# A loop entered two steps earlier, the gate's end moved inside the last steps, and four inverses a row in the first attention

## The diff under test

The reciprocal of the four sums of a row is taken once per head instead of once per output column, and four matmuls with a spread operand replace one transpose. The hardware loop begins at i = 0 instead of i = 2; the waits that differed for the first steps (`xc_ready`) get one count ahead of time. ScalarE loads the Gelu table in the bodies from 0 on and the Exp table only where an Exp follows. One wait ahead of GpSimd's first copy goes. The third stage's block goes; its work is done in three parts, of 12, 2 and 2 tiles, by the engines in and behind the bodies 46 and 47.

```diff
-        g_rsum = sb1("g_rsum", [P, 2, GH, GD])
+        g_rsum = sb1("g_rsum", [P, 2, GH])
...
-                    dve.reciprocal(g_rsum[:, T % 2, :, :], g_sum[:, T % 2, :].unsqueeze(2).to_broadcast([P, GH, GD])
-                                   ).then_inc(a_rsum, 1)
+                    dve.reciprocal(g_rsum[:, T % 2, :], g_sum[:, T % 2, :]).then_inc(a_rsum, 1)
...
-                    pe.transpose(odd[:, DIM:2 * DIM],
-                                 g_rsum[:, T % 2, :, :].rearrange("p h d -> p (h d)"), ident[:, :]).then_inc(a_oTp, 1)
+                    for h in range(GH):
+                        mm = pe.matmul(odd[GD * h:GD * h + GD, DIM:2 * DIM],
+                                       g_rsum[:, T % 2, h:h + 1].to_broadcast([P, GD]), ident[:, :], start=True, stop=True)
+                    mm.then_inc(a_oTp, 1)
...
-            for i in range(-ahead, 2):
+            for i in range(-ahead, 0):
                 body(i)
-            with eng.Fori(2, STEPS - ahead) as i:
+            with eng.Fori(0, STEPS - ahead) as i:
                 body(i)
...
+        ENDS = ((0, 2 * (PAIRS - 2)), (2 * (PAIRS - 2), 2 * (PAIRS - 1)), (2 * (PAIRS - 1), TILES))
...
+                for k, (lo, hi) in enumerate(ENDS):
+                    sp.wait_ge(e_o, k + 1)
+                    for a, b in ((lo, min(hi, BT)), (max(lo, BT), hi)):
+                        if a < b:
+                            r = a // BT
+                            sp.dma_start(out[r, (a - BT * r) * P:(b - BT * r) * P, :].rearrange("(t p) d -> p t d", p=P),
+                                         x0[:, a:b, :]).then_inc(e_out, 16)
...
-                pool.wait_ge(x_new, 1)
                 pool.tensor_copy(xin[:, :, :], x_all[:, 0:2, :]).then_inc(xin_ready, 1)
...
+                act.sem_inc(xc_ready)
...
+                def swish(k):
+
+                    lo, hi = ENDS[k]
+                    act.wait_ge(x_new, STEPS + hi // 2)
+                    act.activation(x_all[:, lo:hi, :], x_all[:, lo:hi, :], ACT.Silu).then_inc(e_g, 1)
...
-                    act.preload_act_table(ACT.Gelu)
+                    if not isinstance(i, int) or i >= 0:
+                        act.preload_act_table(ACT.Gelu)
...
+                    if is_step(i, STEPS - 2):
+                        act.preload_act_table(ACT.Silu)
+                        swish(0)
+                    if is_step(i, STEPS - 1):
+                        act.preload_act_table(ACT.Silu)
+                        swish(1)
+                        swish(2)
...
-                    act.preload_act_table(ACT.Exp)
+                    if not isinstance(i, int) or i == first or 0 <= i < STEPS - 2:
+                        act.preload_act_table(ACT.Exp)
...
+                def blend(k):
+
+                    lo, hi = ENDS[k]
+                    dve.wait_ge(e_g, k + 1)
+                    dve.tensor_tensor(out=s_all[:, lo:hi, :], in0=s_all[:, lo:hi, :], in1=x_all[:, lo:hi, :],
+                                      op=ALU.mult).then_inc(e_m, 1)
+                    if k == 0:
+                        dve.wait_ge(e_x, 16 * BATCH)
+                    dve.wait_ge(e_m, k + 1)
+                    dve.tensor_tensor(out=x0[:, lo:hi, :], in0=x0[:, lo:hi, :], in1=s_all[:, lo:hi, :], op=ALU.add
+                                      ).then_inc(e_o, 1)
...
                     if on(i + 1):
                         moments(i + 1)
+                    if is_step(i, STEPS - 1 - 1):
+                        blend(0)
...
                 steps(dve, 3, body)
+                blend(1)
+                blend(2)
```

More of the change, by code:

```diff
@@ L854, in build @@
         e_x = sem("e_x")
+        e_g = sem("e_g")
+        e_m = sem("e_m")
+        e_o = sem("e_o")
+        e_out = sem("e_out")
         x0 = qk[:, :, :, :].rearrange("p a b c -> p (a b c)")[:, 0:TILES * DIM].rearrange("p (t d) -> p t d", t=TILES)
@@ L886, in steps, with is_step @@
                 body(i)
+        ENDS = ((0, 2 * (PAIRS - 2)), (2 * (PAIRS - 2), 2 * (PAIRS - 1)), (2 * (PAIRS - 1), TILES))
+        def is_step(i, n):
+            return isinstance(i, int) and i == n
         def table_row(p):
@@ L912, in shift_x2 @@
                     after(sp, x2_edge, p)
-                    after(sp, xc_ready, p)
+                    sp.wait_ge(xc_ready, p + 1)
                     sp.dma_start(xs[1:XS_ROWS + 1, :, :], x2[0:XS_ROWS, 1:3, HALF:DIM]).then_inc(xs_moved, 16)
@@ L959, in _ @@
                                  ).then_inc(e_x, 16)
+                for k, (lo, hi) in enumerate(ENDS):
[5 more added lines that the diff above has]
+                                         x0[:, a:b, :]).then_inc(e_out, 16)
+                sp.wait_ge(e_out, 16 * (len(ENDS) + 1))
             @block.gpsimd
@@ L1000, in variance @@
                     pool.wait_ge(mv_ready, p + 1)
-                    after(pool, xc_ready, p)
+                    pool.wait_ge(xc_ready, p + 1)
                     pool.tensor_tensor(out=nmean[:, :], in0=mv[:, :, 0], in1=minus_one[:, 0:2], op=ALU.mult)
@@ L1185, in gated @@
                     ins.then_inc(gl_ready, 1)
+                first = -3
                 def body(i):
@@ L1340, in add_x @@
                         after(dve, x2_edge, p)
-                        after(dve, xc_ready, p)
+                        dve.wait_ge(xc_ready, p + 1)
                     dve.tensor_tensor(out=x2[:, 1 + b, :], in0=at[:, 0:DIM],
@@ L1559, in turn_xc @@
                 def turn_xc(p, at):
-                    pe.wait_ge(xc_ready, p + 1)
+                    pe.wait_ge(xc_ready, p + 2)
                     for b in range(2):
@@ L1662, in _ @@
                 steps(pe, 3, body)
[L1664 to L1698, removed]
 _INS = ['L0_attn_x', 'L0_attn_norm_w', 'L0_attn_Wq', 'L0_attn_Wk', 'L0_attn_Wv', 'L0_attn_Wo', 'L0_attn_gate',
```

## What the kernel has to compute

```python
# s = _L0_attn_ref: 4 heads, causal softmax over 1024 keys
attn = jax.nn.softmax(jnp.where(causal, q @ k.T * scale, -jnp.inf), -1)
s = xn + gate * ((attn @ v) @ Wo)
# g = _L0_ffn_ref
for i in range(6):
    x = attn_layer(shift_tokens(x), Wqkv[i], q_scale[i], k_scale[i], Wo[i]) + x   # 16 heads, window 32
    x = ffn_layer(shift_tokens(x), ln_g[i], ln_b[i], W1[i], b1[i], W2[i], b2[i]) + x
g = silu(x)
out = x0 + s * g
```

## The kernel as it stood

| what | value |
|---|---|
| time, median of three runs | 1766.84 us (1765.43 to 1767.2) |
| the profiled execution's own time | 1766.66 us |
| its span | 1764.9 us |
| TensorE (PE) busy | 1668.1 us, 95% |
| VectorE (DVE) busy | 1527.8 us, 87% |
| ScalarE (ACT) busy | 1262.7 us, 72% |
| GpSimd (POOL) busy | 1376.5 us, 78% |

### One profiled run, no edit

How to read it: one execution, slowest core, us unless ns; L and a number is a source line. 1 busy time by engine, 2 the same in 40 slices (tenths; PEclk the granted TensorE clock), 3 DMA queues, 4 the chain that set the end, 5 groups by cost and what they waited for, 6 DMA issues and landing times. The chain is left out here.

```text
span 1764.9 us, 79004 instructions
## 1 busy us (share of the span) xinstructions
PE 1668.1 (95%) x32896; PEld 1248.0 (71%) x32896; DVE 1527.8 (87%) x2578; ACT 1262.7 (72%) x1928; POOL 1376.5 (78%) x957
## 2 busy tenths in 40 slices
PE   4888799999999999999999999999999999999995
PEld 3565467677777777777777777777777777777764
DVE  3887778789998998999989999899998999989982
ACT  2766467668777787777877778777787777877764
POOL 2311688789889898898988989889898898988970
PEclk7999799999999999999999999999999999999997
DMA  5000122122222222222222222222322222211221
GB/s 137 1 1 2 37 60 60 47 66 61 51 76 59 67 61 56 62 68 67 61 55 52 71 75 61 54 59 55 85 61 53 59 62 68 66 45 48 56 57 50
DMA packets 90313, 101.10 MB, mean 57 GB/s; under 512 B 33426, under 2 KB 48400, under 8 KB 90000
## 3 DMA queue, kind: packets, MB, share of 16 engines
q1 hardware_dynamic: 90256, 100.29, 22.3%
HBM read 20.54 MB, written 1.05 MB: 12 GB/s over the span
## 5 line engine op out<-in xcount | busy, mean ns | idle before, releaser
L1483 PE MATMUL slot<-wqkv,xsT 128*128 (+1 forms) x1152 | 579.2, 619 | 6.5 <-ACT xsT L1084 3.5
L983 POOL TENSOR_TENSOR rnorm<-ssm,minus_half 128x16 f32<-128x16 f32 x192 | 554.8, 2905 | 26.1 <-DVE ssm L1284 25.9
L976 POOL TENSOR_TENSOR qk<-qk,qk_sin 128x1024 f32<-128x1024 f32 x192 | 454.2, 2366 | 24.8 <-DVE qk_sin L1267 24.8
L1029 POOL TENSOR_TENSOR probs<-probs,rtotal 128x512 f32<-128x512 f32 x192 | 198.1, 1042 | 159.4 <-DVE rtotal L1328 159.4
L1483 PEld LDWEIGHTS slot<-wqkv,xsT 128*128 128x128 f32 x1152 | 193.5, 194 | 164.2 <-issue 148.8
L1259 DVE TENSOR_TENSOR qk<-slot,rot_l 128x1024 f32<-128x1024 f32 x192 | 233.8, 1218 | 39.5 <-ACT squares L1094 17.7
L1293 DVE TENSOR_TENSOR qk<-qk,rnorm 128x1024 f32<-128x1024 f32 x192 | 233.6, 1217 | 1.2 <-POOL qk L976 1.2
L1267 DVE TENSOR_TENSOR qk_sin<-slot,rot_l 128x1024 f32<-128x1024 f32 x192 | 233.1, 1214 | 0.0
L1277 DVE TENSOR_REDUCE ss<-squares 128x16 f32<-128x1024 f32 x192 | 229.9, 1198 | 1.6 <-ACT squares L1094 1.1
L1544 PE MATMUL slot<-PT,Vw 64*64 64x32 f32 x9216 | 202.6, 221 | 9.2 <-issue 9.1
L1544 PEld LDWEIGHTS slot<-PT,Vw 64*64 64x64 f32 x9216 | 191.1, 136 | 20.9 <-issue 16.5
(11 more groups left out here) (149 smaller groups left out, 3132.5 us busy)
## 6 DMA issues: line engine op xcount, KB each, us to landing
Vw<-V SPq DMA_DIRECT2D x384, 128.0 KB
Vw<-V SPq DMA_DIRECT2D x384, 64.0 KB
wqkv<-in_L_ffn_Wqkv SPq DMA_DIRECT2D x30, 256.0 KB
wo<-in_L_ffn_Wo SPq DMA_DIRECT2D x24, 128.0 KB
xs<-x SPq DMA_DIRECT2D x48, 56.0 KB
w<-in_L_ffn_W SPq DMA_DIRECT2D x6, 341.0 KB, 3.2
wqkv<-in_L_ffn_Wqkv SPq DMA_DIRECT2D x1, 1536.0 KB
qk<-in_L_attn_x SPq DMA_DIRECT2D x4, 256.0 KB, 3.0
```

The source lines that it names most:

```text
L976: pool.tensor_tensor(out=qk[:, b, which, :], in0=qk[:, b, which, :], in1=qk_sin[:, which, :], op=ALU.add).then_inc((uq_done, uk_done)[whic ...
L983: pool.tensor_tensor(out=rnorm[:, b, h], in0=ssm[:, b, h], in1=minus_half[:, h], op=ALU.pow).then_inc((rq_done, rk_done)[which], 1)
L1029: pool.tensor_tensor(out=pr, in0=pr, in1=rtotal[:, b, HP * g:HP * g + HP].unsqueeze(2) .to_broadcast([P, HP, KEYS]), op=ALU.mult).then_inc ...
L1483: mm = pe.matmul(at[:, BANK * h:BANK * h + BANK], xsT[:, b * P:(b + 1) * P], w, start=True, stop=True)
```

## Measured

Change in run time: -0.57%.

The changed kernel takes 1755.1 us (median of five, 1753.56 to 1755.49) against 1765.43 us before (median of five): a ratio of 0.9943, 95% interval 0.9924 to 0.9963, or 10.3 us less.

The account below looks back on a forecast made before the run. It took VectorE to run almost without a gap in the first attention, and the loop's entry and the end to have their own limits. 6 + 5 + 1 + 5.6 - 1.6 = 16 us saved gave 1751 us, range 1743 to 1760.

Parts of the forecast that it names:

- the term for the first attention: First attention: VectorE runs almost without a gap; 12 us of reciprocals leave it, half counted as gain, 6 us.
- the three that were reckoned: First attention, TensorE: three more matmuls per tile, overlapping; in the slower case in series, 13.4 us (slower: 0.05).
- The entry: Loop's entry: starting at i = 0 makes one slow step warm but leaves an entry and cold first pass; 5 us saved.
- 8.4 us of excess in two steps: Loop's entry: two steps from first to third residual take 71.7 us, against 31.64 us for each following step.
- The first bodies' loads and wait: First bodies of the steps: table loads and a wait that leave them give 1 us.
- The end: Behind the last residual: 10.5 us shrink to 4.9 us, saving 5.6 us, less 1.6 us charged ahead of step 46's residual.
- The charge: Last steps: twelve tiles' product and sum, 4.1 us, stand ahead of step 46's residual, whose PSUM slot transposes need; 1.6 us lost.

## Review

### Why the prediction was nearly right, and which step missed

Forecast were 16 us less, 1751 us within 1743 to 1760; measured were 10.3 us less, 1755.1 us against 1765.43. The direction and the mechanisms of entry and end held; the term for the first attention was mis-sized (6 us against about 1) and makes most of the difference.

**Main cause of the gain.** It lies in two places, the end and the loop's entry. In the two profiled executions the time from the last residual on fell from 10.9 to 4.3 us, of which 2.0 us were given back in the last steps, and the time from the start of the 48 steps to residual 3 (the sum that closes step 3) fell from 218.4 to 211.8 us. The runs agree in kind: with the new end and the table loads and the wait that left the first bodies alone (the loop entered at 2 and the inverse as before the change) the kernel took 1759.24 us against 1765.94 us, 6.7 us less; the entry at 0 alone, in the kernel before, gave 1762.01 us, 3.9 us less. These sum to 10.6 us where 10.3 were measured, but the sum is only a guide, as the parts act on each other, and which of the two is larger is not shown: their intervals overlap.

**The first attention: 6 us forecast, about 1 us shown. This is the step that failed.** The prediction took half of the 12 us of VectorE's reciprocals as gain, because VectorE ran almost without a gap. That was read from one line's wait, 13.8 us; over all its lines VectorE was idle for 22.7 of the 130 us. The reciprocals did shrink by 12.4 us, but VectorE's wait for TensorE's scores grew by 9.8 us (13.6 to 23.4), and its idle time in all by 10.9. From the close of the first tile to that of the last the stage took 117.7 us instead of 119.0, and 116.9 to 118.3 us with the short inverse against 118.4 to 119.0 us with the old one over the ten traces. With the old inverse put back the changed kernel took 1757.66 us, not separable from 1755.3. The four added matmuls were the suspect, as they are seven more matmul records per tile and not the three that were reckoned; but a kernel with the short inverse and one transpose, without them, took 1754.49 us, so they cost next to nothing there. VectorE was busy most of the time, but it had slack in the round of scores, maxima, exponentials and transposes; emptying it moved the wait from one engine to another. What sets the pace of that round is not shown; TensorE was busy for 111 of the 130 us before and 114 after.

**The entry: 5 us forecast, 2 to 4 us shown beside the old inverse.** That the first steps are slow was read rightly, and so was that a first pass costs: TensorE pauses, mostly for 1 to 2.8 us, at some places in each body met for the first time, and behind some pauses it runs at a lower granted clock (twelve matmuls 7.85 us against 5.4 us). Every such pause in the ten traces ended 1.2 to 1.7 us after a packet of instructions had arrived, and the loop's later passes have neither. The size that the forecast was drawn from was read too small: 8.4 us of excess in two steps, with a register operation at 353.6 us taken for the third residual, which came at 354.66; the loop's first pass was slow too (34.9 us), and up to residual 3 the excess over warm steps of 31.56 us is 13.1 us. That a cautious 5 us came near the result is in part luck. With the loop entered at 4 the kernel took 1778.66 us, 11 us more than at 2 (by the ratios), so steps that were warm become slow once they are written out.

What the prediction had no term for is that this price varies: in the changed kernel the entry at 2 took 1767.57 us with the new inverse and 1759.24 us with the old one. TensorE's code of the bodies is the same; ahead of them stand 112 more matmul records and as many weight loads (page of the profile), the pauses fall at other places of the bodies, and they sum to 19.8 instead of 14.0 us. The last bodies vary too: with the entry at 0 alone in the kernel before, the early steps gained 7.6 us in the trace, and the steps from residual 44 to 47 lost 3.5. That a shift of the bodies against the blocks in which instructions arrive does this fits all of it. That it makes the whole 8 us between the two kernels is argued, not shown: their profiled executions were among the shortest and differ by 1.8 us, and no kernel with idle filler instructions was tried.

**The first bodies' loads and wait: 1 us forecast, 1.2 us seen.** VectorE's first rotary product, early in the steps, came 7.2 us after their start instead of 8.4 us.

**The end: 5.6 less 1.6 us forecast, 6.6 less about 2.2 us in the traces.** From the start of the last residual to the end it took 4.3 us instead of 10.9. The charge was larger than reckoned for two reasons that it had no term for. While VectorE's product of twelve tiles ran, GpSimd's small product of the last step's statistics took 1.59 us instead of 0.20, which delayed the input of the last step's transposes by 1.4 us. The twelve tiles' sum then waited 1.29 us for its input from memory, so that the residual that frees the transposes' slot came later still, which makes the other 0.8 us. With the end put back in its own block the ratio was 0.9958 against 0.9941, 3 us of net gain with overlapping intervals.

### What to carry to other kernels

In a ring of engines that hand work to each other, a high busy share (VectorE's 107 of 130 us in the first attention) is no sign that an engine sets the pace: sum its idle time over all lines first, and look at which wait grows when its work shrinks. Bodies that run once are not free beside a hardware loop; here an earlier entry was worth 2 to 13 us, by what else stood in the kernel. Compare variants by many executions, because one profile can be of a lucky one (1757 us where the median was 1768). Before work is moved under a pipeline's last steps, see what it stands ahead of and which engine works beside it: here it cost 2.2 us, and placing it behind the residual that frees the next buffer was not tried.

### What the runs showed of the hardware that was not expected

- Code that TensorE meets for the first time, written out or in a loop's first pass, costs pauses of 0.5 to 2.8 us without any wait in the profile, each ended 1.2 to 1.7 us after a packet of instructions had arrived; later passes of a loop have neither, at 31.55 us a step.
- Eleven more instruction packets of some 16 KB came with two more bodies written out: 32, 43 and 54 for the entry at 0, 2 and 4, and 1755, 1768 and 1779 us with the new inverse.
- The same change, four matmuls instead of one transpose in the first stage, cost about 9 us or nothing, by whether two bodies a hundred us later were written out or looped.
- A GpSimd product of 128x2 took 1.59 us instead of 0.20 beside a VectorE product of 128x1536, in all seven traces in which the two met.
